# Gated cross-attention of a fused transformer kernel: where the softmax is normalised, and by which engine

## The edit

ScalarE's exponentials also write their row sums (`accum_out`). VectorE takes the reciprocal of these 128x4 sums and multiplies the 128x1024 probabilities in place, before TensorE turns them. The products with ones, the 128x256 reciprocal and the final multiplication go; a copy of 128x256 takes the place of the latter. Turning, values and what follows come one iteration later (s-2, s-3), with a third buffer of probabilities, and the branch too. The keys of sequence b+1 are requested ahead of the values of sequence b.

```diff
-        probs = k.sb(ctx, "probs", [P, 2, 4, CTX])
+        probs = k.sb(ctx, "probs", [P, 3, 4, CTX])
...
-            return (s - 6) // 4 if s >= 6 and (s - 6) % 4 == 0 else None
+            return (s - 7) // 4 if s >= 7 and (s - 7) % 4 == 0 else None
...
-                for b in range(2, BATCH):
-                    load_keys(k, sp, 3, kv, k.kv3, 2048, b)
-                    load_values(k, sp, 3, kv, k.kv3, 2048, b)
+                for b in range(2, BATCH + 1):
+                    if b < BATCH:
+                        load_keys(k, sp, 3, kv, k.kv3, 2048, b)
+                    if b > 2:
+                        load_values(k, sp, 3, kv, k.kv3, 2048, b - 1)
...
-                    g = s - 1
+                    g = s - 2
                     if 0 <= g < n:
-                        pe.wait_ge(k.sem("exp_ready"), g + 1)
+                        pe.wait_ge(k.sem("probs_scaled"), g + 1)
...
-                    g = s - 2
+                    g = s - 3
...
-                        for t in range(2):
-                            for part in range(2):
-                                for r in range(2):
-                                    i = 2 * r + t
-                                    last = nc.tensor.matmul(k.banks[64 * r:64 * r + 64, 6, 4 * SEQ + t * P:4 * SEQ + (t + 1) * P], ones[:, :],
-                                                            probsT[:, g % 2, part, i * P:(i + 1) * P], start=(part == 0), stop=(part == 1))
...
-                            last = nc.scalar.activation(probs[:, s % 2, i, :], score(s)[:, i, :], ACT.Exp, bias=rowmax[:, s, i:i + 1], scale=scale)
+                            last = nc.scalar.activation(probs[:, s % 3, i, :], score(s)[:, i, :], ACT.Exp, bias=rowmax[:, s, i:i + 1], scale=scale,
+                                                        accum_out=rowsum[:, s, i:i + 1])
...
+                    g = s - 1
+                    if 0 <= g < n:
+                        dve.wait_ge(k.sem("exp_ready"), g + 1)
+                        link(nc.vector.reciprocal(rowsum[:, g, :], rowsum[:, g, :]))
+                        nc.vector.tensor_tensor(probs[:, g % 3, :, :], probs[:, g % 3, :, :], rowsum[:, g, :].unsqueeze(2).broadcast_to([P, 4, CTX]),
+                                                ALU.mult).then_inc(k.sem("probs_scaled"), 1)
...
-                        link(nc.vector.reciprocal(rinv[:, :], k.banks[:, 6, 4 * SEQ:8 * SEQ]))
...
-                        nc.vector.tensor_tensor(oT[:, j % 2, 4 * half:4 * half + 4, (b % PER_TILE) * SEQ:(b % PER_TILE + 1) * SEQ],
-                                                k.banks[:, 6, 0:4 * SEQ].rearrange("p (c q) -> p c q", q=SEQ),
-                                                rinv[:, :].rearrange("p (c q) -> p c q", q=SEQ), ALU.mult).then_inc(k.sem("normed"), 1)
+                        nc.vector.tensor_copy(oT[:, j % 2, 4 * half:4 * half + 4, (b % PER_TILE) * SEQ:(b % PER_TILE + 1) * SEQ],
+                                              k.banks[:, 6, 0:4 * SEQ].rearrange("p (c q) -> p c q", q=SEQ)).then_inc(k.sem("normed"), 1)
```

More of the change, by code:

```diff
@@ L1681, in layer3_xattn @@
         q_tile = k.sb(ctx, "q_tile", [P, 2, heads, P])
-        ones = k.sb(ctx, "ones_half", [P, 64])
-        probs = k.sb(ctx, "probs", [P, 2, 4, CTX])
+        probs = k.sb(ctx, "probs", [P, 3, 4, CTX])
         probsT = k.sb(ctx, "probsT", [P, 2, 2, BANK])
         oT = k.sb(ctx, "oT", [P, 2, heads, P])
-        rinv = k.sb(ctx, "row_inverse", [P, 4 * SEQ])
+        rowsum = k.sb(ctx, "rowsum", [P, n, 4])
         rowmax = k.sb(ctx, "rowmax", [P, n, 4])
@@ L1706, in _ @@
             def _(sp):
-                for b in range(2, BATCH):
-                    load_keys(k, sp, 3, kv, k.kv3, 2048, b)
-                    load_values(k, sp, 3, kv, k.kv3, 2048, b)
+                for b in range(2, BATCH + 1):
[3 more added lines that the diff above has]
+                        load_values(k, sp, 3, kv, k.kv3, 2048, b - 1)
             @block.gpsimd
             def _(pool):
-                nc.gpsimd.memset(ones[:, :], 1.0).then_inc(k.sem("ones_ready"), 1)
                 pool.wait_ge(k.sem("gate_open"), 1)
@@ L1740, in _ @@
                     queries(0, half)
-                for s in range(n + 5):
+                for s in range(n + 6):
                     if s < n:
@@ L1775, in _ @@
                             for i in range(4):
-                                last = nc.tensor.transpose(k.banks[:, 4 + part, i * P:(i + 1) * P], probs[:, g % 2, i, part * P:(part + 1) * P],
+                                last = nc.tensor.transpose(k.banks[:, 4 + part, i * P:(i + 1) * P], probs[:, g % 3, i, part * P:(part + 1) * P],
                                                            k.ident[:, :])
                         last.then_inc(k.sem("probs_turned"), 1)
-                    g = s - 2
+                    g = s - 3
                     if 0 <= g < n:
@@ L1786, in _ @@
                             pe.wait_ge(k.sem("normed"), g)
-                        else:
-                            pe.wait_ge(k.sem("ones_ready"), 1)
                         for t in range(2):
@@ L1794, in _ @@
                                         i, f = 2 * r + t, 2048 + part * inner + c * P + 64 * r
[L1795 to L1798, removed]
-                        for t in range(2):
-                            for part in range(2):
-                                for r in range(2):
-                                    i = 2 * r + t
-                                    last = nc.tensor.matmul(k.banks[64 * r:64 * r + 64, 6, 4 * SEQ + t * P:4 * SEQ + (t + 1) * P], ones[:, :],
-                                                            probsT[:, g % 2, part, i * P:(i + 1) * P], start=(part == 0), stop=(part == 1))
+                                        last = nc.tensor.matmul(k.banks[64 * r:64 * r + 64, 6, (2 * t + col) * SEQ:(2 * t + col + 1) * SEQ],
+                                                                kv[:, b % 2, f:f + 64],
+                                                                probsT[:, g % 2, part, i * P + col * SEQ:i * P + (col + 1) * SEQ],
+                                                                start=(part == 0), stop=(part == 1))
                         last.then_inc(k.sem("out_ready"), 1)
@@ L1818, in _ @@
                     queries_out(0, half)
-                for s in range(n + 1):
+                for s in range(n + 2):
                     if s < n:
                         act.wait_ge(k.sem("rowmax_ready"), s + 1)
-                        if s >= 2:
-                            act.wait_ge(k.sem("probs_turned"), s - 1)
+                        if s >= 3:
+                            act.wait_ge(k.sem("probs_turned"), s - 2)
                         for i in range(4):
-                            last = nc.scalar.activation(probs[:, s % 2, i, :], score(s)[:, i, :], ACT.Exp, bias=rowmax[:, s, i:i + 1], scale=scale)
+                            last = nc.scalar.activation(probs[:, s % 3, i, :], score(s)[:, i, :], ACT.Exp, bias=rowmax[:, s, i:i + 1], scale=scale,
+                                                        accum_out=rowsum[:, s, i:i + 1])
                         last.then_inc(k.sem("exp_ready"), 1)
```

## The computation

```python
xn = _layernorm(x, ln_gamma, ln_beta)
q = (xn @ w_q).reshape(B, SQ, NUM_HEADS, DIM_HEAD)     # B 16, SQ 64, 16 heads of 64
kv = context @ w_kv                                    # SK 256
k, v = jnp.split(kv, 2, axis=-1)
scores = jnp.einsum('bqhd,bkhd->bhqk', q * SCALE, k)
attn = jax.nn.softmax(scores, axis=-1)
out = jnp.einsum('bhqk,bkhd->bqhd', attn, v).reshape(B, SQ, INNER)
out = out @ w_out + b_out
return out * jnp.tanh(gate[0])
```

## Where the time went without the edit

| what | value |
|---|---|
| time, median of 3 runs | 2941.28 us (2940.17 to 2944.24) |
| the profiled execution's own time | 2932.6 us |
| its span | 2930.7 us |
| mean granted TensorE clock over the span | 0.856 of full speed |
| granted TensorE clock, 1110 to 1305 us | 1.00 |
| reciprocals of the 32 units (L1858), first and last start | 1121.5 and 1308.2 us |
| keys and values, issue to landing | 5.4 us median |

### One profiled run, no edit

How to read it: one execution, slowest core, us unless ns; L and a number is a source line. 1 busy time by engine, 2 the same in 40 slices (tenths; PEclk the granted TensorE clock), 3 DMA queues, 4 the chain that set the end, 5 groups by cost and what they waited for, 6 DMA issues and landing times. The chain is left out here.

```text
span 2930.7 us, 41836 instructions
## 1 busy us (share of the span) xinstructions
PE 2090.6 (71%) x14948; PEld 1418.4 (48%) x14948; DVE 2089.2 (71%) x5311; ACT 1097.8 (37%) x2265; POOL 900.1 (31%) x616
## 2 busy tenths in 40 slices
PE   6577777777668579975666568798886766466668
PEld 3355555555546367762124346447775454111135
DVE  3999999999945464555984766673553345798984
ACT  2334343433323224434332356442333334433322
POOL 2222222222204110002870022044330032398960
PEclk8788888888868689997898789998997789697989
DMA  4111111111110015420000023100000200000000
GB/s 176 54 58 62 58 62 58 62 58 62 58 38 3 31 42 201 174 106 34 0 0 1 9 93 100 48 0 1 1 1 1 74 30 30 0 1 0 0 0 15
DMA packets 41766, 131.95 MB, mean 45 GB/s; under 512 B 4448, under 2 KB 10720, under 8 KB 35680
## 3 DMA queue, kind: packets, MB, share of 16 engines
q1 hardware_dynamic: 41568, 129.36, 11.9%
HBM read 82.16 MB, written 47.19 MB: 44 GB/s over the span
## 5 line engine op out<-in xcount | busy, mean ns | idle before, releaser
L2910 POOL TENSOR_TENSOR sub_drive<-sub_delta_u,xn_tok 128x512 f32<-128x512 f32 x192 | 402.6, 2136 | 53.2 <-ACT xn_tok L2891 53.2
L989 DVE MATCH_REPLACE8 sub_topk_work<-sub_topk_best,sub_topk_work 128x256 f32<-128x256 f32 x896 | 356.3, 409 | 0.0
L2879 PE MATMUL banks<-sub_state_out,ident 128*128 128x512 f32 x384 | 254.1, 752 | 138.6 <-DVE sub_state_out L2930 137.6
L2920 DVE TENSOR_TENSOR_SCAN sub_state<-sub_decay,sub_drive 128x512 f32<-128x512 f32 x192 | 318.8, 1662 | 19.0 <-POOL sub_drive L2910 19.0
L982 DVE MAX8 sub_topk_best<-sub_topk_work 128x8 f32<-128x256 f32 x896 | 312.6, 411 | 0.0
L1035 POOL TENSOR_TENSOR sub_probs<-sub_probs,sub_topk_work 128x1024 f32<-128x1024 f32 x32 | 75.6, 2362 | 583.1 <-ACT sub_topk_work L610 583.1
L2879 PEld LDWEIGHTS banks<-sub_state_out,ident 128*128 128x128 f32 x384 | 69.6, 219 | 296.3 <-DVE sub_state_out L2930 293.8
L2897 ACT ACTIVATE sub_decay<-sub_delta,sub_neg_a 128x504 f32 x192 | 133.4, 713 | 161.0 <-DVE sub_state L2920 161.0
L487 PE MATMUL banks<-fold,sub_own_out 128*128 128x64 f32 x64 | 21.8, 443 | 208.6 <-DVE sub_own_out L660 208.6
L868 PE MATMUL banks<-ctx_feat,weights 128*128 128x256 f32 x512 | 149.6, 446 | 12.1 <-ACT weights L909 12.1
L875 PE MATMUL banks<-weights,ctx_feat 128*128 128x512 f32 x256 | 132.9, 646 | 10.9 <-ACT weights L909 10.9
(11 more groups left out here) (555 smaller groups left out, 5165.8 us busy)
## 6 DMA issues: line engine op xcount, KB each, us to landing
kv<-weights SPq DMA_DIRECT2D x144, 256.0 KB, 2.0
sub_kv_pairs<-kv SPq DMA_DIRECT2D x32, 1024.0 KB, 6.3
kv<-weights SPq DMA_DIRECT2D x16, 512.0 KB, 2.6
sub_kv_pairs<-kv SPq DMA_DIRECT2D x16, 512.0 KB, 3.6
ctx_feat<-in_ctxT SPq DMA_DIRECT2D x1, 4096.0 KB, 15.7
sub_kv_pairs<-kv SPq DMA_DIRECT2D x16, 256.0 KB, 3.9
sub_ctx_rows<-in_ctx SPq DMA_DIRECT2D x1, 4096.0 KB, 14.1
weights<-in_w SPq DMA_DIRECT2D x1, 3771.0 KB, 20.4
```

The lines of the kernel that those rows point to most:

```text
L989: step(nc.vector.match_replace(work[:, g % 2, i, :], best[:, i, :], src[:, i, :], NEG))
L2879: nc.tensor.matmul(k.banks[:, c, :], k.ident[:, :], part[:, i % NP, :], start=(n == 0), stop=(n == STATES - 1)).then_inc(k.sem("parts_used ...
L2910: nc.gpsimd.tensor_tensor(drive[:, i % ND, :], du[:, c, cols], brow[:, n % (AHEAD + 1), :], ALU.mult).then_inc(k.sem("drive_ready"), 1)
L2920: nc.vector.tensor_tensor_scan(state[:, i % NS, :], decay[:, i % NB, :], drive[:, i % ND, :], 0.0, ALU.mult, ALU.add).then_inc(k.sem("scan ...
```

## Timing with the edit

The edit saved 1.4% of the run time.

The changed kernel takes 2901.05 us (median of 4 runs, 2893.09 to 2904.55) against 2940.73 us for the kernel before (4 runs): ratio 0.9859, interval 0.9835 to 0.9883, so 1.4% faster. The profiled execution of the changed kernel took 2903.89 us with a span of 2901.8 us, and is one of the longer two of its four.

A forecast was written before the change was run, and what follows sets the result against it. The prediction took TensorE's time and waits as the bound. Its terms, 31 + 8 - 8 - 2 = 29 us plus some 3 us of small waits, made 32 us saved: 2909 us, range 2899 to 2922.

The forecast's parts named there:

- The bound: Mid-pipeline: TensorE bounds, busy 28.25 of 30 us, against 17.92 for VectorE and 13.53 for ScalarE.
- The products, counted as 31 us: On TensorE: removing the products with ones gives back 0.98 us in each of 32 units, 31 us.
- The waits for the normalised outputs, counted as 8 + 3 us: TensorE: 8 of 12.1 us idle before the branches returns, plus some 3 us of small waits in light iterations.
- ScalarE's sums, counted as a loss of 8 + 2 us: Longer exponentials delay turning: 1 us in each of 8 light iterations, about 2 us in the last four units.
- The way to slower: Scores, maxima, exponentials, scaling in series: 6.6 us a unit against 6.02, costing 19 us, giving 2960; slower 0.03.
- the loads' new order: Loads of keys and values: they land in 5.4 us and have two iterations of 5 us.
- The price of the 128x1024 multiplication: On VectorE: the added scaling of the probabilities takes 1.225 us, by its like.
- VectorE was to get slightly lighter: VectorE loses the reciprocal, gains a 1.225 us multiplication and a tiny reciprocal; net slightly lighter.

## Looking back

### Why the prediction was right, and where its terms were off

**The cause.** The fourth sublayer's attention is bound by TensorE, and the change took work and waits off it. In the sublayer TensorE's busy time fell from 189.1 to 162.3 us and its idle time from 21.9 to 8.0 us. Of the 40.7 us by which the sublayer fell (211.0 to 170.3 us), the products with ones are 25.3 us: with them put back into the changed kernel the sublayer took 195.6 us. The other 15.4 us are nearly all waits: in the kernel before TensorE sat 12.1 us in front of the branches (the projections of finished tiles) and 5.3 us in front of the values until VectorE had taken its 1.76 us reciprocal and multiplied. With only these two replaced by a copy in the kernel before, the sublayer fell by 18.4 us to 192.6 us. The two shares add up to 43.7 us, 3 us too much, since the longer pipeline costs something at its start and end; at its start TensorE waits once for 2.46 us for turned probabilities, and the next products run at up to 1.99 us where they take 1.09. The new order of the loads was not tried on the kernel before, but TensorE never waited there in front of the scores, which need the keys, so the order alone had nothing to give back there.

**The bound.** The prediction held that TensorE's time and its waits are what counts, and that was right. TensorE went from 28.25 to 29.71 busy us of 30 in mid-pipeline, and both kernels with the products and a short normalisation took 23.2 us for four units, although their pipelines differ.

**The products, counted as 31 us.** Too much by 6 us. The term was 32 times the 0.98 us from one block's start to the next. What the kernel got back was 0.82 us a unit in mid-pipeline and 25.3 us in all. Without the products in between, the values last 1.09 us where they lasted 0.99; why they do was not tried. And in two iterations of four short waits of 0.1 to 0.2 us appear, for VectorE's copy and for ScalarE's.

**The waits for the normalised outputs, counted as 8 + 3 us.** Too little. Two thirds of the branch waits were expected back, and 3 us of small waits elsewhere; the former fell from 12.1 to 1.4 us of idle time, and those in front of the values from 5.3 to 0.6 us. That makes 15 us.

**ScalarE's sums, counted as a loss of 8 + 2 us.** This term failed as a whole. It put the four exponentials with their sums at 2.7 us by adding up durations of instructions that overlap. They take 1.9 us. It then had ScalarE hold up the light iteration, the one of four without queries or branch, by 1 us; that iteration takes 3.21 us, and not the 4 that the term implied, and 3.13 us with the sums left out. With the sums left out of the changed kernel the sublayer took 169.6 us instead of 170.3, so the loss is about 0.7 us.

**The sum.** 32 us were predicted and 39.7 measured, within the range. Against the measured gain the terms were 6 us too high, 4 us too low and, for the loss, 9 us too high. That these errors partly cancel is luck. The main mechanism was right; the term for ScalarE's sums is the one that was most mis-sized, 10 us expected and 0.7 measured.

**The way to slower.** The prediction named one: scores, maxima, exponentials and scaling one after the other for each unit, 6.6 us a unit, with a lag of two iterations that speaks against it. The runs bear out that the lag decides. With the old lag of one iteration a unit took 6.2 to 6.9 us, and the changed kernel 2954.22 us, 0.57% over the kernel before, with 44.2 us of waits for the scaling. This holds for VectorE's order of work as it is, with the maxima of the next unit ahead of the scaling; the other order was not tried. The prediction gave the loads' new order no price beyond saying that two iterations were enough to land. With the order put back alone the kernel took 2947.34 us, 0.30% over before. So the lag and the order, which take no work off any engine, each lose all of the gain if left out.

**VectorE.** The price of the 128x1024 multiplication was taken from its like, 1225 ns, and measured 1225 ns. VectorE was to get slightly lighter, and its busy time in the sublayer fell from 118.2 to 105.6 us. The Trainium skill's page "VectorE: DVE Perf Modes", in the section "The TRN2 errata", gives (N+151)/0.96 ns for an fp32 addition of two tensors of N elements a partition; for N = 1024 that is an estimate of 1224 ns by that page, and this trace agrees, with 1225 ns for a multiplication with a broadcast operand. The same page says in "First, the fixed hardware budget" that the reciprocal divides iteratively. No run here shows the division itself, but this trace shows its cost: 256 elements took 1758 ns as a reciprocal and 423 ns as a copy, while the reciprocal of 4 elements took 171 ns. So here it paid to divide the sums while they are still one number a row.

### What to carry to other kernels

Where TensorE is the bound, a row sum made by a product with ones costs most of its place in the order of work (0.82 of 0.97 us here), and ScalarE makes the same sum in passing for almost nothing. Normalising before the turn also shortens the chain from the values to the projection. The new stage in the chain needed one more iteration of lag and one more buffer here. With the longer lag, a transfer that is requested behind a later event comes too late unless it is moved ahead of it, and then the gain turns into waits that are larger than itself. Price an instruction that follows itself by the distance from start to start, not by the sum of durations, and price a block that is removed by what the pieces around it will last without it.

### What the runs showed of the hardware

A wait on TensorE can cost more than its length. Behind one of 2.65 us and one of 2.89 us the granted clock fell from 1.00, which is 2.4 GHz, to the lower level of 1.2 GHz for part of the next stretch (a mean of 0.57 over 4 us in one kernel, of 0.72 over 6 us in another), and the pieces behind the wait took up to 1.97 us where they take 1.04. It does not follow from the wait's length alone: the kernel with the old lag had eleven waits of 2.89 us, and long pieces followed six of them, while behind the others the values took their usual 1.15 us. In the kernel with the old order of loads TensorE was busy 14 us longer with the same products, beside 31 us more of idle time.

The read of ScalarE's accumulator has a record of 0.19 to 0.25 us (median 0.20), but an exponential of 128x256 with its read starts 0.46 us behind the one before it, against 0.37 us without (three take 1.20 us and four 1.57).

Of TensorE, a block of 32 products of 64 columns lasted 0.99 us before a block with the same moving tile, and 1.09 us before the scores. It is small, but it comes 32 times.
